# Expert tables and zero tiles moved into the last attention round, with another group order in that round

**Profile.** One profiled execution on the slowest core, in us unless ns is written; L12 is line 12 of the kernel. 1 busy time (PEld: TensorE's weight loads), 2 busy tenths in 40 slices (PEclk: granted clock), 3 DMA queues, 4 the chain that ended last, 5 costly groups with the idle time before them and its releaser, 6 DMA issues.

```text
span 2283.4 us, 29080 instructions
## 1 busy us (share of the span) xinstructions
PE 1868.7 (82%) x9502; PEld 1236.0 (54%) x9502; DVE 1336.1 (59%) x2792; ACT 1126.2 (49%) x1956; POOL 1016.5 (45%) x1122
## 2 busy tenths in 40 slices
PE   5999999999999989999999999899925924535474
PEld 2765566566556656655665666576515922323243
DVE  5566756766685666567566756756512434646543
ACT  1455555555555555555554555555512416656621
POOL 4332444335254433534452444435132468888324
PEclk9999999999999999999999999999967967767787
DMA  1000000000000000000000000000216732222123
GB/s 45 1 1 5 1 13 8 5 5 12 9 1 10 10 5 3 13 10 1 8 12 6 3 10 8 1 6 12 76 46 197 210 67 36 34 36 35 19 73 105
DMA packets 104047, 66.11 MB, mean 29 GB/s; under 512 B 11405, under 2 KB 98202, under 8 KB 103898
## 3 DMA queue, kind: packets, MB, share of 16 engines
q1 hardware_dynamic: 71866, 39.11, 6.2%
q0 software_dynamic: 24832, 21.58, 4.8%
q10 hardware_dynamic: 7200, 3.54, 0.6%
HBM read 35.67 MB, written 28.53 MB: 28 GB/s over the span
## 4 chain that ended last, share of the span: by engine, by line
PE 59%; DVE 14%; POOL 13%; issue 6%; SPq 4%; ACT 2%; DMA 2%; POOLq 1%; ACTq 0%; DVEq 0%
PE ring L988 10%; PE acc L1028 9%; POOL acc_all L677 9%; PE ring L1011 7%; PE ring L1016 5%; PE ring L1015 5%; PE ring L1017 5%; DVE negmax L1436 4%; PE ring L991 3%; DVE rot_a L1427 2%; DVE rot_b L1428 2%; PE misc L926 2%; SPq L508 1%; POOL xs L690 1%; PE misc L933 1%
## 5 line engine op out<-in xcount | busy, mean ns | idle before, releaser
L1436 DVE TENSOR_REDUCE negmax<-ring 128x1 f32<-128x512 f32 x1024 | 694.2, 688 | 442.1 <-PE ring L988 253.4
L744 ACT ACTIVATE probs<-ring 128x512 f32<-128x512 f32 x1024 | 603.9, 597 | 605.7 <-PE ring L1017 406.3
L988 PE MATMUL ring<-kmask,qrep 96*128 96x512 f32 x1024 | 454.5, 444 | 73.4 <-DVE negmax L1436 71.6
L1011 PE MATMUL ring<-qrep,kmask 128*128 128x512 f32 x1024 | 414.3, 405 | 9.8 <-ACT probs L744 9.4
L988 PEld LDWEIGHTS ring<-kmask,qrep 96*128 96x128 f32 x1024 | 192.8, 188 | 284.4 <-DVE negmax L1436 153.0
L626 POOL TENSOR_TENSOR rot_a<-rot_a,rot_b 128x512 f32<-128x512 f32 x128 | 163.3, 1276 | 212.6 <-DVE rot_b L1428 212.2
L1028 PE MATMUL acc<-probs,vext 128*9 128x512 f32 x2048 | 249.5, 605 | 0.1
L581 POOL TENSOR_TENSOR pool_spare<-neghalf 128x1 f32<-128x1 f32 x64 | 12.3, 193 | 515.4 <-ACT krep L737 513.1
L677 POOL DMA_INDIRECT acc_all<-ys,slots x128 | 215.3, 1682 | 45.7 <-issue 37.4
L1011 PEld LDWEIGHTS ring<-qrep,kmask 128*128 128x128 f32 x1024 | 194.6, 190 | 65.1 <-ACT qrep L753 14.6
L631 POOL TENSOR_TENSOR u_lo<-rot_a,u_hi 128x512 fp32r<-128x512 f32 x128 | 165.5, 1293 | 98.0 <-ACT u_hi L749 98.0
(11 more groups left out here) (302 smaller groups left out, 2804.2 us busy)
## 6 DMA issues: line engine op xcount, KB each, us to landing
ys<-y_tm SPq DMA_DIRECT2D x40, 256.0 KB, 2.7
zin<-xs SPq DMA_DIRECT2D x120, 64.0 KB, 2.2
zin<-xs SPq DMA_DIRECT2D x40, 66.0 KB, 1.9
zin<-xs ACTq DMA_DIRECT2D x40, 64.0 KB, 2.3
xs<-zeros SPq DMA_DIRECT2D x33, 64.0 KB, 1.5
x_in<-in_x SPq DMA_DIRECT2D x8, 256.0 KB, 2.8
xs<-xk,slots POOLq DMA_INDIRECT x128, 2.3
acc_all<-ys,slots POOLq DMA_INDIRECT x128, 3.3
```

Of the source, the lines that this page charges most:

```text
L744: act.activation(probs[:, i % NPROB, :], ring2[:, i % 2, :], ACT.Exp, scale=float(HD) ** -0.5).then_inc(ring2_free, 1)
L988: ins = pe.matmul(ring1[:, r % 2, :], qrep[0:96, g % 3, t * P:(t + 1) * P], kmask[0:96, HG * (g % 3) + h, :], start=True, stop=not rel(g))
L1011: ins = pe.matmul(ring2[:, r % 2, :], kmask[:, HG * (g % 3) + h, at_keys], qrep[:, g % 3, :], start=True, stop=not rel(g))
L1436: dve.tensor_reduce(negmax[:, g % 2, t, h:h + 1], ring1[:, r % 2, :], AX.X, ALU.max, negate=True).then_inc(ring1_free, 1)
```

**Timings so far.**

| | us |
|---|---|
| median of 3 runs | 2284.73 (2282.28 to 2287.87) |
| the profiled execution: its own time | 2285.16 |
| the profiled execution: span in the trace | 2283.4 |
| TensorE busy | 1868.7 (82%) |
| TensorE busy from 1600 to 1610 | 9.55 |
| TensorE busy from 1672 to 1696 | 0.00 |
| TensorE busy from 1696 to 1718 | 2.72 |
| VectorE busy / ScalarE busy / GpSimd busy | 1336.1 / 1126.2 / 1016.5 |

**Task.**

```python
xn = _layernorm(x)
# plain attention, 16 heads of 8
att = softmax(einsum('bhqd,bhkd->bhqk', q, k) / sqrt(8));  out0 = att @ v @ w_out + b_out + xn
# attention with relative positions, then the experts
att = softmax((q @ k + shifted(q @ (pe @ wp))) * scale);   src = xn + att @ v @ wo
x2 = _layernorm(src, ln2_g, ln2_b)
sel = sigmoid(x2 @ sel_w);  scores, idx = top_k(sel, 4)
gate = (one_hot(idx, 32) * scores[..., None]).sum(-2)
h = relu(einsum('bsd,edh->bseh', x2, keys))
moe_out = einsum('bseh,ehd,bse->bsd', h, values, gate)
x = x + out0 + (src + moe_out)
...                                   # layer 1
```

**Change tried.** Four things change. The tables of layer 0 become steps ("table", three of them) of the attention's list in the last round. SyncE's tiles of zeros move ahead of the meeting of the engines. In the last round alone the fourth relative group moves from place 5 to place 4 of the round, and all that hangs on the last relative group (router, scatters, load of the expert weights) moves with it by 16 slots. The tables get a place in SBUF that lies over the attention's x_in and the first part of xn, which are no longer read then.

```diff
-KIND = (0, 0, 1, 0, 1, 0, 1, 1)
-HEADS_OF = (0, 1, 0, 2, 1, 3, 2, 3)
+TOKENS = 4096
+ROUNDS = TOKENS // T
+KIND = (0, 0, 1, 0, 1, 0, 1, 1) * (ROUNDS - 1) + (0, 0, 1, 0, 0, 1, 1, 1)
+HEADS_OF = (0, 1, 0, 2, 1, 3, 2, 3) * (ROUNDS - 1) + (0, 1, 0, 2, 3, 1, 2, 3)
-LAST_REL, LAST_PLAIN = 5, 7
+LAST_REL, LAST_PLAIN = (5,) * (ROUNDS - 1) + (4,), 7
...
+TABLES_PLACE = (16 + NPROB + 3 * HG + 3 + 8 + 1 + 4 + 1 + 2 + 1) * T + 2 * TT * 32
...
-        r = b + 16 * LAST_REL
+        r = b + 16 * LAST_REL[it]
         put(r + 25, "onT", it, 0)
...
             put(r + 62 + 4 * n, "scatter", it, n)
+        if it == rounds - 1:
+            for n in range(3):
+                put(r + 57 + 4 * n, "table", it, n)
...
-    MISC = order_of(steps, ("zT", "v", "shift", "heads", "onT", "out", "x2T", "sel", "rank"))
+    MISC = order_of(steps, ("zT", "v", "shift", "heads", "onT", "out", "x2T", "sel", "rank", "table"))
...
-             ("ends", [E0, 32], F32),
+            [("tables_place", [P, TABLES_PLACE], F32), ("ends", [E0, 32], F32),
...
-            sp.wait_ge(ring2_free, RING2["prob", GROUPS * (rounds - 1) + LAST_REL, 15] + 1)
+            sp.wait_ge(ring2_free, RING2["prob", GROUPS * (rounds - 1) + LAST_REL[-1], 15] + 1)
             sp.dma_start(keys[:, :].rearrange("d (e s) -> d e s", e=E0), io["keys"].rearrange("e d s -> d e s"))\
                 .then_inc(experts_loaded, 16)
...
-            sp.drain().then_inc(attention_done, 1)
-            sp.wait_ge(attention_done, ENGINES)
-
             def zero_tails(n_e, tail_t, sorted_rows, width, total, count):
...
             zero_tails(E0, tail_i, xs0, P, 2 + E0, 1)
             sp.wait_ge(scattered, rounds * TT * TOPK * 16)
+            sp.drain().then_inc(attention_done, 1)
+            sp.wait_ge(attention_done, ENGINES)
             sp.wait_ge(table_dve, 3)
...
# TensorE
+                elif what == "table":
+                    pe.wait_ge(cums_ready, rounds)
+                    if n:
+                        pe.wait_ge(table_dve, n)
+                    misc_turn(step)
+                    expert_tables(E0, TILES0, cums[:, TT, :], width, past, n).then_inc(misc_full, 1)
             pe.drain().then_inc(attention_done, 1)
             pe.wait_ge(attention_done, ENGINES)
...
-            expert_tables(E0, TILES0, cums[:, TT, :], width, past, 0)
+            pe.wait_ge(table_dve, 3)
...
# VectorE
+                elif what == "table":
+                    misc_filled(step)
+                    expert_tables(E0, TILES0, P, tail_i, count, ends, width, past, expert_i, place_i, n)
+                    dve.wait_ge(table_dve, n + 1)
+                    dve.tensor_copy(spare[:, :], neghalf[:, 0:1]).then_inc(misc_free, 1)
             dve.drain().then_inc(attention_done, 1)
             dve.wait_ge(attention_done, ENGINES)
...
-            expert_tables(E0, TILES0, P, tail_i, count, ends, width, past, expert_i, place_i, 0)
```

More of the change, by code:

```diff
@@ L34 @@
 (S1, K1), (S2, K2) = [(-float(z.real), float(z.imag) ** 2) for z in np.roots(ERF_A[::-1]) if z.imag > 0]
-KIND = (0, 0, 1, 0, 1, 0, 1, 1)
-HEADS_OF = (0, 1, 0, 2, 1, 3, 2, 3)
+TOKENS = 4096
+ROUNDS = TOKENS // T
+KIND = (0, 0, 1, 0, 1, 0, 1, 1) * (ROUNDS - 1) + (0, 0, 1, 0, 0, 1, 1, 1)
+HEADS_OF = (0, 1, 0, 2, 1, 3, 2, 3) * (ROUNDS - 1) + (0, 1, 0, 2, 3, 1, 2, 3)
 GROUPS = 2 * NG
 NPROB = 12
-LAST_REL, LAST_PLAIN = 5, 7
+LAST_REL, LAST_PLAIN = (5,) * (ROUNDS - 1) + (4,), 7
 PV = (10, 10, 18, 18)
-TOKENS = 4096
 CAP = TOKENS + P
@@ L104, in attention_steps @@
         for h in range(HG):
-            if KIND[g % GROUPS] == 0:
+            if KIND[g] == 0:
                 put(16 * g - 25 + 4 * h, "rot", g, h)
@@ L236, in build @@
          _, pm_f, pos_f, wpart, colrows,
-         keys, vals, gate_up, down_w, zin, xinT, hT, key_t, y_tm, ends, past, width, expert_i,
-         place_i, tail_i, count, moved, chosen, hop,
+         keys, vals, gate_up, down_w, zin, xinT, hT, key_t, y_tm, chosen, hop,
+         _, ends, past, width, expert_i, place_i, tail_i, count, moved,
          xn1, z1, xfT, xn1T, qkT, q1T, k1T, ls1, ls2, v1, o1, _, lz, la, lt, lp, sgn, sg, hm, xes, lg, m81, i81,
@@ L258, in build @@
              ("hT", [P, 2, T], F32), ("key_t", [P, 2, 4, P], F32), ("y_tm", [P, 3, 4, P], F32),
-             ("ends", [E0, 32], F32),
+             ("chosen", [P, TT * TOPK, E0], F32), ("hop", [P, TT * TOPK], F32)],
+            [("tables_place", [P, TABLES_PLACE], F32), ("ends", [E0, 32], F32),
              ("past", [E0, TILES0], F32), ("width", [E0, 32], F32), ("expert_i", [1, TILES0], I32),
-             ("place_i", [1, TILES0], I32), ("tail_i", [1, E0], I32), ("count", [E0, 32], F32), ("moved", [P, E0], F32), ("chosen", [P, TT * TOPK, E0], F32), ("hop", [P, TT * TOPK], F32)],
+             ("place_i", [1, TILES0], I32), ("tail_i", [1, E0], I32), ("count", [E0, 32], F32), ("moved", [P, E0], F32)],
             [("xn1", [P, 2, TT, P], F32), ("z1", [P, TT, P], F32), ("xfT", [P, T], F32), ("xn1T", [P, T], F32),
@@ L415, in rel @@
         def rel(g):
-            return KIND[g % GROUPS] == 0
+            return KIND[g] == 0
         def rel_count(g):
-            return g // GROUPS * NG + HEADS_OF[g % GROUPS]
+            return g // GROUPS * NG + HEADS_OF[g]
         def u_of(g):
-            return HEADS_OF[g % GROUPS] % 2
+            return HEADS_OF[g] % 2
         LAP = [0, 4 * P, 7 * P, 9 * P, 10 * P]
@@ L915, in _, with expert_tables @@
             ins.then_inc(pe_prep, 1)
+            def expert_tables(n_e, n_t, cum, width_t, past_t, n):
+                if n == 0:
+                    pe.matmul(misc[0:32, 128:128 + n_e], ones[:, 0:32], cum, start=True, stop=True)
+                    return pe.matmul(misc[0:n_e, 0:32], cum, ones[:, 0:32], start=True, stop=True)
+                if n == 1:
+                    pe.matmul(misc[0:n_e, 64:96], tri[0:n_e, 0:n_e], width_t[0:n_e, 0:1].to_broadcast([n_e, 32]),
+                              start=True, stop=True)
+                    return pe.matmul(misc[:, 448:448 + n_e], width_t[0:n_e, 0:1].to_broadcast([n_e, P]),
+                                     below[0:n_e, 0:n_e], start=True, stop=True)
+                pe.matmul(misc[:, 0:n_t], ones[0:n_e, :], past_t[0:n_e, :], start=True, stop=True)
+                return pe.matmul(misc[:, 256:256 + n_t], width_t[0:n_e, 1:2].to_broadcast([n_e, P]), past_t[0:n_e, :],
+                                 start=True, stop=True)
             def misc_turn(step):
@@ L960, in _ @@
                     pair_turn(step)
-                    pe.wait_ge(pair_free, PAIR["proj", g // GROUPS, KIND[g % GROUPS]] + 1)
-                    gl, a = HEADS_OF[g % GROUPS], KIND[g % GROUPS]
+                    pe.wait_ge(pair_free, PAIR["proj", g // GROUPS, KIND[g]] + 1)
+                    gl, a = HEADS_OF[g], KIND[g]
                     pe.matmul(pair[:, 0, :], strip[:, gl, 0:4, :], q_hi[:, a, :], start=True, stop=False)
@@ L973, in _ @@
                         pe.wait_ge(wpu_ready, 1)
-                    head = HEADS_OF[g % GROUPS] * HG + n
+                    head = HEADS_OF[g] * HG + n
                     q = qrep[0:96, g % 3, :]
@@ L1023, in _ @@
                     if n == 0:
-                        pe.wait_ge(misc_free, MISC["v", g // GROUPS, KIND[g % GROUPS]] + 1)
+                        pe.wait_ge(misc_free, MISC["v", g // GROUPS, KIND[g]] + 1)
                         if g:
@@ L1028, in _ @@
                         ins = pe.matmul(acc[32 * h:32 * h + HD + 1, :],
-                                        vext[:, KIND[g % GROUPS], n, HG * HEADS_OF[g % GROUPS] + h, :],
+                                        vext[:, KIND[g], n, HG * HEADS_OF[g] + h, :],
                                         probs[:, (g * 16 + HG * n + h) % NPROB, :], start=n == 0, stop=n == TT - 1)
@@ L1223, in _ @@
             pe.wait_ge(fin_free, rounds)
-            expert_tables(E1, TILES1, cums1[:, TT, :], width1, past1, 3)
+            for n in range(3):
+                expert_tables(E1, TILES1, cums1[:, TT, :], width1, past1, n).then_inc(table_pe, 1)
+                pe.wait_ge(table_dve, 4 + n)
             of_group1 = {}
@@ L1326, in _, with expert_tables @@
             dve.wait_ge(pool_prep, 9)
+            def expert_tables(n_e, n_t, unit, tail_t, count_t, ends_t, width_t, past_t, expert_t, place_t, n):
+                if n == 0:
+                    dve.tensor_tensor(tail_t[:, :], misc[0:1, 128:128 + n_e], room[0:1, 0:n_e], ALU.add)\
+                        .then_inc(tail_ready, 1)
+                    after(dve.tensor_copy(count_t[:, 0:1], misc[0:n_e, 0:1]))
+                    after(dve.tensor_scalar(ends_t[:, :], tiles_f[0:n_e, 0:32], count_t[:, 0:1], None, ALU.is_lt))
+                    after(dve.tensor_reduce(count_t[:, 1:2], ends_t[:, :], AX.X, ALU.add))
+                    after(dve.tensor_scalar(width_t[:, 0:1], count_t[:, 1:2], float(P), None, ALU.mult))
+                    dve.tensor_scalar(width_t[:, 1:2], count_t[:, 1:2], float(-P), float(CAP), ALU.mult, ALU.add)\
```

(20 more changed lines are left out.)

**Predicted.** The prediction took the serial chain between attention and the first expert stage (scatters, tables, zeros, fetch of sorted rows) as the bound there. Its sum was 2284.7 - 30 + 1, about 2255.5 us, range 2248 to 2265.

**Effect.** Run time went down by 1.1%.

| | before | with the change |
|---|---|---|
| median, us | 2285.78 (2282.28 to 2287.87, 4 runs) | 2261.41 (2258.1 to 2263.82, 4 runs) |
| ratio to before | | 0.9894, 95% interval 0.9876 to 0.9912 |
| the profiled execution: its own time / span | 2285.16 / 2283.4 | 2263.82 / 2262.0 |

The kernel is faster by 24.4 us. 2255.5 was forecast, with a range of 2248 to 2265 that holds the result.

A forecast was written before the change was run, and what follows sets the result against it.

The forecast's parts named there:

- The main cause: Between attention and first expert stage: tables and 19.09 us of zeros leave the series after the scatters and go under them.
- an earlier router: Last round: the router runs 16 slots earlier, counted as only 9 us, with the first scatter at about 1662.
- vanish under the scatters: SyncE's zeros, issued from about 1661 to near 1681, are hidden; the contrary case had them slow the scatters by 10 us.
- The cost of the order: Last round's attention: 1 us allowed for the new group order and the table steps on TensorE and VectorE.
- The forecast's sum rule: Last round's groups: if costs add, a relative group with relative maxima takes 27.0 us and the sum is unchanged.
- the plain groups beside plain maxima: Last round's attention: a plain group with a plain group's maxima beside it takes 17.7 us, the last one about as long.
- 22.9 us for the scatters: GpSimd's last-round scatters: the last one ends 22.9 us after the first scatter at about 1662, drained at 1687.
- not at 1692: Start of the expert stage: TensorE's first transpose comes near 1692, 30 us earlier, and the stage behind shifts as a whole.

**Why the prediction was right, and which of its steps failed.**

**The main cause was named rightly.** Of the 30 us that were forecast, about 21 were to come from tables and zeros (7 us instead of 27.8 from the last scatter to the first transpose of sorted rows) and 9 from an earlier router. The 32 tiles of zeros, which SyncE writes behind the experts' rows, were 19.1 us of issue between GpSimd's last scatter and the first fetch of sorted rows; moved ahead of the meeting of the engines, they were to vanish under the scatters. In the trace the stretch from the end of the last scatter to the first transpose fell from 27.8 to 5.8 us, by 22.0. Shown by a run: with the zeros alone put back behind the meeting of the engines the kernel took 2283.56 us, 22 us more than the 2261.41 with the change, and nearly the 2286.82 that the kernel before took beside it. With the old group order and the rest of the change it took 2264.52, so 22 of the 24 us need no new order. (The forecast's sum, 2284.7 - 30 + 1, is 2255.7; it was given as about 2255.5.)

**The tables were credited too freely.** The prediction spoke of tables and zeros in one series. The tables, made by TensorE and VectorE, cost only 0.8 us there: with them made early but the zeros late, the zeros' issue began 2.65 us after the last scatter's end instead of 3.47, because SyncE had always needed only their first product, the row counts.

**The step that failed: 9 us by which the router, moved one group forward, was to bring the first scatter forward.** It brought it forward by 0.6 us. From the start of group 2 of the last round's eight groups (numbered 0 to 7, four heads each) to the first scatter it was 132.8 us before and 132.2 after. (With tables and zeros moved but the old order kept it was 137.0, in an execution whose clock fell in the last group.) Two things ate the 9 us.

First, the scatters wait for all 16 scaled copies of the token rows, which ScalarE makes. Counted from group 2 the first copy did come 9.9 us earlier, but the last one ended only 0.5 us earlier. In the old order 13 of them came behind the last exponential and ran close together, 9.0 us for all (1661.4 to 1670.4). In the new order each stands behind one exponential of the last two groups, and they took 18.4 us (1655.1 to 1673.5). The prediction saw that they share ScalarE and did not see that they also take over the exponentials' waits for TensorE. Shown by runs: with the copies put two to a slot in the last round, nothing else changed in the code, the first scatter came 9.5 us sooner after group 2, released by the row numbers instead, and the time was 2255.32 us. The clock was down for less time in that execution. Between two kernels whose clock was held up by added matmuls, the same edit brought the first scatter 6.4 us sooner and the time from 2260.78 to 2252.60 us.

Second, and worth less, the last groups are longer. TensorE's granted clock fell from 2.4 to 1.2 GHz three times between 1636 and 1680, and the last group took 23.3 us instead of 18.0. With 40 unused matmuls added on TensorE the clock held, the last group took 19.7 us, and the first scatter came 2.1 us sooner. But the time, 2260.78 us, did not move by anything measurable. The Trainium skill, TensorE: Matmul & The Clock Gate, section "What's actually happening", says that "the default state is throttled, and activity releases the throttle"; the trace agrees, at 0.50 of full clock from 1688 to 1704, where TensorE did nothing, and at 1.00 in every stretch up to 1680 with the added matmuls. The third of the falls is not the new order's: with the new order alone the clock fell twice and the last group took 20.0 us, and with the table steps put into it as well it fell a third time and the group took 23.3.

**The cost of the order was sized too small.** 1 us was allowed for it and the table steps on the two engines. The groups 2 to 7 took 11.4 us longer in all. The forecast's sum rule did hold for the relative group beside another one (27.1 us, forecast 27.0; relative groups are those of the attention with relative positions), but the plain groups beside plain maxima took 19.0 and 20.1 us, not 17.7, and the last one 23.3, not 18.0. Group 2, whose neighbours were thought to leave it as it was, took 24.1 us instead of 20.9, with the clock at 1.00 in both; ScalarE waited 5.6 us in it for GpSimd's part of the relative positions (rot_a) instead of 1.4, but no run tests that cause. Holding the clock up took back only 4.0 of the 11.4 us. The 11.4 us cost little by themselves, since the scatters run beside the last group's end: with the order alone changed, the attention ended later and the first transpose, counted from group 2, came 0.4 us sooner.

**The zeros under the scatters may cost something.** The prediction took 22.9 us for the scatters as before; they took 24.8, since the second one started 6.1 us after the first one instead of 4.2. Where the zeros began after the first scatter, as with the copies put two to a slot, the old 4.2 us stood. But in two other kernels that began the zeros ahead of the first scatter it was 4.3 and 4.7 us, so the size of this cost is not settled.

**What made up for it was luck.** The first transpose of sorted rows came at 1704.9 and not at 1692, 13 us late, yet the time is only 6 us off. Counted from group 2 it came 20.6 us sooner than before, not 30; by that alone the kernel would take 2285.8 - 20.6 = 2265.2 us, just past the upper end of the stated range (2248 to 2265). The rest of the 24.4 us is not in the stretch that the change touches. In the two profiled executions the part behind the first transpose took 557.1 us instead of 561.5, with the same instructions, and the four timed runs of the change lie up to 5.7 us below the profiled one. Over eight kernels that part lay between 554.7 and 561.5; the new order alone, on the kernel before, measured 6 us faster with all of it in that part in its one trace. Why it varies was not found. Ahead of the last round the traces show one source: TensorE's clock is down at different times in each execution of the same code, and behind two such places group 2 begins 3.6 us later in the changed kernel's trace.

**What to carry to other kernels.**

Where a stage ends with a meeting of all engines, look in the timeline for work behind it that needs only an early result: here 19 us of zero tiles needed only the row counts, and moving them was nearly the whole gain. A producer moved forward in a software-pipelined list is as late as its slowest input, and an input interleaved one to one with another stage's instructions takes over that stage's waits; look at what releases the first consumer, and pack those instructions. When heavy groups are moved away from the end of a stage, check TensorE's granted clock in what is left there, and whether it sets the time at all: here it made the last group 3.6 us longer and holding it up won nothing measurable.

**What the runs showed of the hardware.**

- A stretch with less work for TensorE does not always lower its clock. Before, it was busy for 2.03 of 4 us from 1644 to 1648 and kept 1.00; in the changed kernel it was busy for 2.70 of 4 us from 1632 to 1636 and the clock stood at 0.50 from 1640 to 1644. With the old group order and the rest of the change it also fell, at 1648.
- At the granted clock 0.50 a product of the exponentials with the values took 1048 ns, and at 1.00 it took 594 ns, in the same kernel.
- GpSimd's second scatter starts 4.2 us after the first one when SyncE issues nothing or begins its writes 2.9 or 3.2 us after the first scatter, and 6.1, 4.7 and 4.3 us after it in three runs where SyncE had begun its 32 writes 3.6, 4.0 and 3.5 us before the first scatter. From the second one on they follow each other every 1.27 us in all runs.
